# 96 more edge columns placed by one-hot matmuls, and 112 columns of the second list scattered earlier

**Profile.** The page is one execution under the profiler, slowest core; times in us unless marked ns, Lnnn a source line. Parts: engine busy times, 40 slices in busy tenths (PEclk is TensorE's granted clock), DMA queues, the critical chain, the costliest instruction groups (busy, mean ns, idle before and its releaser), DMA issues. The chain is left out here.

```text
span 6738.1 us, 108063 instructions
## 1 busy us (share of the span) xinstructions
PE 4895.4 (73%) x22434; PEld 3348.4 (50%) x22435; DVE 3367.3 (50%) x10508; ACT 1501.9 (22%) x3455; POOL 4343.6 (64%) x4476
## 2 busy tenths in 40 slices
PE   5678877777776409999516888887788787833992
PEld 3453266666665409999413333333433333323992
DVE  7687666666665811111025555554555555463115
ACT  0005634444443105555200000000000000001551
POOL 5777477777776567777765777777377777702003
PEclk7759989999998559999756566666765666555996
DMA  4100044444446331111033333334333333442113
GB/s 147 36 1 1 7 104 105 107 106 105 107 106 89 115 112 37 37 37 37 19 107 108 105 105 104 104 105 101 99 105 104 105 105 105 102 128 78 36 36 123
DMA packets 312125, 569.27 MB, mean 84 GB/s; under 512 B 102616, under 2 KB 207410, under 8 KB 310592
## 3 DMA queue, kind: packets, MB, share of 16 engines
q0 software_dynamic: 192496, 409.66, 24.0%
q1 hardware_dynamic: 96048, 136.12, 5.9%
q10 hardware_dynamic: 23328, 21.24, 0.9%
HBM read 469.64 MB, written 97.06 MB: 84 GB/s over the span
## 5 line engine op out<-in xcount | busy, mean ns | idle before, releaser
L518 POOL DMA_INDIRECT all_big<-table,all_big x2784 | 2677.2, 962 | 1043.6 <-issue 846.2
L746 PE MATMUL conv_ps_o<-all_big 128*128 128x256 f32 x3520 | 1802.6, 624 | 444.4 <-DMA all_big<-table,all_big 206.4
L746 PEld LDWEIGHTS conv_ps_o<-all_big 128*128 128x128 f32 x3520 | 808.3, 282 | 1438.1 <-DVE all_big L757 1132.9
L766 DVE TENSOR_TENSOR all_big<-all_big,conv_ps_o 128x256 f32 x1760 | 741.4, 421 | 1095.8 <-PE conv_ps_o L746 992.2
L192 POOL DMA_INDIRECT list_b<-first_place_b x831 | 802.4, 966 | 303.3 <-issue 261.0
L192 POOL DMA_INDIRECT list_a<-all_big x545 | 554.2, 1017 | 216.5 <-issue 171.1
L588 PE MATMUL att_ps_o<-all_big 128*128 128x256 f32 x2048 | 534.2, 408 | 42.6 <-DVE all_denom L642 41.2
L757 DVE TENSOR_SCALAR all_big<-all_lane_row,all_big 128x128 f32<-128x128 f32 x1760 | 526.4, 299 | 14.3 <-issue 14.2
L1188 POOL DMA_INDIRECT all_big<-results,all_out_gather x150 | 161.3, 1076 | 523.6 <-PEq L1885 437.7
L588 PEld LDWEIGHTS att_ps_o<-all_big 128*128 128x128 f32 x2048 | 403.3, 208 | 98.3 <-DVE all_denom L642 45.0
L602 PE MATMUL att_ps_a<-all_ident_h,all_big 128*128 128x128 bf16 x1024 | 232.4, 227 | 264.4 <-DMA all_big<-table,all_big 234.3
(11 more groups left out here) (301 smaller groups left out, 6429.8 us busy)
## 6 DMA issues: line engine op xcount, KB each, us to landing
all_big<-table,all_big POOLq DMA_INDIRECT x2784, 2.7
slots<-pre_zeros SPq DMA_DIRECT2D x1, 13568.0 KB
ea_x<-slots SPq DMA_DIRECT2D x106, 128.0 KB
results<-ea_y ACTq DMA_DIRECT2D x106, 128.0 KB
list_b<-first_place_b POOLq DMA_INDIRECT x831, 3.2
table<-all_big SPq DMA_DIRECT2D x50, 256.0 KB
list_a<-all_big POOLq DMA_INDIRECT x545
all_big<-in_e0w SPq DMA_DIRECT2D x1, 8192.0 KB
```

What stands on the lines that cost most here:

```text
L518: pool.indirect_dma_start(out=rows[s][:, j, :], out_offset=None, in_=table, in_offset=bass.IndirectOffsetOnAxis(ap=records[:, u * G + j, 0 ...
L746: ins = nc.tensor.matmul(ps_o[p][:], onehot[p][:, j, :], rows[s][:, j, :], start=j == 0, stop=j == G - 1)
L766: v.tensor_tensor(acc, acc, ps_o[s % 2][:], ALU.add).then_inc(s_acc, 1)
```

**Old kernel.**

| what | before |
|---|---|
| three runs, median | 6740.27 us (6738.75 to 6744.51) |
| the profiled execution's own time | 6739.8 us |
| its span in the profile | 6738.1 us |
| last one-hot matmuls in the preparation | about 830 us |
| first gather of attention | 843.4 us |
| last expert tile taken by VectorE, first expert stage | 3289.9 us |
| last list_b column issued by GpSimd | 3441.2 us |

**Reference program.**

```python
edge_index = jnp.stack([src, dst])
x = x + _L0_gnn_ref(_layernorm(x), edge_index, ...)      # attention: row = src, sums by row
x = x + _L0_ffn_ref(_layernorm(x)[None], ...)[0]         # 8 experts, top 2
x = x + _L1_gnn_ref(_layernorm(x), edge_index, ...)      # two convolutions: sums by dst
x = x + _L1_ffn_ref(_layernorm(x)[None], ...)[0]         # 8 experts, top 1

# attention                                  # convolution
row, col = indices[0], indices[1]            msg = h[src] * norm[:, None]
v = leaky_relu(a1[row] + a2[col])            out = segment_sum(msg, dst)
ev = exp(v - segment_max(v, row)[row])
out = segment_sum((ev / s[row])[:, None] * h[col], row)
```

**Patch.** The columns placed by one-hot matmuls go from 286 to 382 (`XP`, the columns of list_a that GpSimd scatters, from 544 to 448, and `WIDTHS` so that a chunk begins there). Behind its list_a columns GpSimd waits for the places of list_b and scatters the first 112 columns (`FIRST`) into list_b, still in the preparation. While the first mixture is routed it scatters the next 96, as many as before, and in the first expert stage the remaining 623 instead of 735.

```diff
-WIDTHS = (64, 224, 256, 256, 32)
+WIDTHS = (64, 192, 192, 256, 128)
...
-XP = 544
+XP = 448
 XN = EC - XP
...
-EARLY = 96
+FIRST = 112
+EARLY = FIRST + 96
...
         s_sent = [cx.sem(f"sent{h}") for h in range(2)]
+        s_second = [cx.sem(f"second{h}") for h in range(2)]
...
             scatter_edges(pool, [*range(XP), EC], place_a, m.list_a, s_sent, s_pass, r.s_places)
+            pool.wait_ge(r.s_places, 2 * CHUNKS)
+            pool.sem_inc(s_pass, 1)
+            scatter_edges(pool, range(FIRST), m.place_b, m.list_b, s_second, s_pass, None)
...
-            scatter_edges(pool, range(EARLY), m.place_b, m.list_b, s_early, s_pass, None)
+            scatter_edges(pool, range(FIRST, EARLY), m.place_b, m.list_b, s_early, s_pass, None)
             scatter_rows(pool, m.slots, xs, idx, 2, s_xs, s_sent, s_pass)
```

**Outcome.** Run time went down by 0.67%.

| what | before | after |
|---|---|---|
| median (four runs each) | 6740.08 us | 6696.82 us (6691.26 to 6697.78) |
| span of the profiled execution | 6738.1 us | 6696.1 us |
| first one-hot column made, last one made | 533.0, 827.3 us | 535.8, 928.8 us |
| first gather of attention | 843.4 us | 944.9 us |
| first row scattered to the experts while routing | 2363.5 us | 2469.8 us |

The ratio of after to before is 0.9933, with a 95% interval of 0.9916 to 0.995: the change makes the kernel 0.7% faster.

The account below looks back on a forecast made before the run. It took the one-hot matmuls to end the preparation last and GpSimd's list_b scatter to end the first expert stage last: 6740 + 99 - 143 = 6696 us, between 6687 and 6709 us, with 0.93 for faster.

Parts of the forecast that it names:

- The added one-hot columns cost 99 us, all on the path: Late preparation, one-hot matmul loop ending last: 96 added columns at 1.028 us add 99 us, ending near 929 us.
- the 4 us allowed for the new chunks: Preparation, ranking: chunks of 192, 192 and 128 share the same work; nothing put down, give or take 4 us.
- 143 us come off the expert stage: First expert stage, GpSimd ending last: 112 list_b columns go, nearly 143 us off the path, scatter ending near 3298 us.
- GpSimd's extra columns in the preparation are free: Preparation: 16 columns more on GpSimd, some 20 us, ending near 800 us, before the matmuls near 929 us.
- The price of a column, taken from the expert stage: GpSimd's scatter: 1.276 us per column, from 118 steps in the expert stage, used for the preparation too.
- A fall of the TensorE clock could turn it round: One-hot loop: clock 1.00 to 0.50, added columns about 1.9 us each, 183 us, total 6781 us; given little, slower 0.03.

**Why the prediction was right.**

The kernel takes 6696.8 us instead of 6740.1 us because GpSimd's scatter into list_b held up the end of the first expert stage by about 150 us (150.8 us from the last expert tile to the last column) with no other engine at work, and 112 of its columns now run in the preparation. That stage, from the first row sent to the experts to the next stage, shrank by 144.8 us; the preparation grew by 101.5 us.

**The added one-hot columns cost 99 us, all on the path: right.** From the first to the last column made, the loop grew from 294.3 to 393.0 us, that is 98.7 us for 96 columns, 1.028 us each. It started 2.8 us later as well, within the 4 us allowed for the new chunks and the rest ahead of it. With the 96 added one-hot columns alone, and no list_b column moved, the kernel took 6842.7 us, against 6738.3 us for the kernel before.

**143 us come off the expert stage: right.** There the later of two ends counts, the last list_b column and the last expert tile. The last column followed the last tile by 150.8 us before and by 6.7 us after, so GpSimd still sets the end and 112 columns at 1.276 us each came off in full. With 160 columns instead of 112 moved, GpSimd idled for 58 us at the end, the tile ended the stage, and the kernel took 6689.3 us. The stage was 10.2 us shorter than with 112: the remaining 6.7 us and a cheaper end of the stage were the last that GpSimd had to give there.

**GpSimd's extra columns in the preparation are free: right.** The prediction had GpSimd end near 800 us and the matmuls near 929 us; they ended at 802.6 and 931.5 us. The price of a column, taken from the expert stage, was too low: beside the one-hot loop the 112 columns took GpSimd 1.386 us each, against 1.276 us. That hid behind the matmuls. Nor did the scatter slow the loop: it took 393.0 us here, and 393.1 us in the kernel with the one-hot columns alone, where GpSimd was done at 646.1 us.

**A fall of the TensorE clock could turn it round: it did not happen.** The granted clock was 1.00 in every stretch of the loop up to 930 us, added columns included. What the added columns would cost at 0.50 is an estimate that no run tested (and its sum, 6740 + 183 - 143, gives 6780 us and not 6781).

**The agreement to 1 us is partly luck.** The stretch from attention to the first row sent grew by 4.8 us and the rest of the kernel shrank by 3.5 us; neither was forecast. The rest took 3286.0 to 3291.4 us over all profiles, two of them of the kernel before, so its 3.5 us are scatter. The 4.8 us lie mostly in attention, which took 1355.9 and 1357.3 us before, and 1357.9 to 1365.0 us in six kernels with a changed preparation; whether that is scatter is open.

**What the prediction did not see: the 96 one-hot columns earned nothing that can be told from scatter.** It charged 99 us for them without asking what would happen without them. With only the 112 list_b columns moved and 286 one-hot columns as before, the kernel took 6702.0 us, 36 us less than the kernel before beside it; the whole change gave 43 us, and the intervals of the two ratios overlap. GpSimd then ends the preparation, and attention starts at 944.9 us, the same as with 382 one-hot columns. One worker's overrun is exchanged for the other's: in the changed kernel GpSimd idles for 142 us while the matmuls finish. Splitting the work so that both end together, at 314 one-hot columns, with 90 list_b columns in the preparation and 28 more in a wait of 37 us while routing, gave 6636.6 us; 318 one-hot columns gave 6625.1 us (the kernel before took 6738.3 and 6735.1 us beside them; the two splits are not told apart).

**What to carry to other kernels.**

Where two engines share a stage, write down when each ends and what a unit of work costs it: a unit taken from the later one counts only until the other becomes the last, and the best split is where both end together. A unit moved to another stage is worth the difference between the two stages' overhangs, so look for a stage where that engine idles before paying another engine to make room for it. Charge also the end of the stage itself, which costs differently behind different engines.

**What the runs showed of the hardware.**

**The end of a stage costs more behind GpSimd's indirect DMAs than behind VectorE.** From the end of the last scattered column to the next stage's first instruction it took 12.1, 10.7 and 10.4 us in three preparations and 7.4 us in the expert stage; from the end of VectorE's last instruction it took 1.7 us where the matmuls were last, and 2.9 us where the last expert tile was. The landing is a small part: with the 112 list_b columns moved alone, GpSimd's last columns in the preparation landed 2.1 us from their issue, and the last packets on its queue moved before 925 us, 11 us ahead of the next stage's first instruction at 935.8 us. The Trainium skill, "DMA: Bandwidth & Descriptors", section "Anatomy of one DMA — SWDGE (gpsimd) path", puts the fixed cost of such a DMA at about 2.0 us, most of it the receipt from memory. The 2.1 us agree with that. What the rest of the time is spent on, no run here shows.

**GpSimd issues columns more slowly beside the one-hot loop, and the loop keeps its pace.** Timeline of GpSimd in the kernel after, beside the one-hot loop and then alone at the end of the expert stage:

```profile
668.44 1.04 POOL L193 DMA_INDIRECT list_b<-first_place_b  x1 [0.30 <-issue]
669.78 0.96 POOL L193 DMA_INDIRECT list_b<-first_place_b  x1 [0.30 <-issue]
671.04 1.20 POOL L193 DMA_INDIRECT list_b<-first_place_b  x1 [0.30 <-issue]
...
3399.34 0.95 POOL L193 DMA_INDIRECT list_b<-first_place_b  x1 [0.30 <-issue]
3400.60 0.96 POOL L193 DMA_INDIRECT list_b<-first_place_b  x1 [0.31 <-issue]
```

The issue of a column takes 0.96 us alone, and 0.96, 1.20 and 1.04 us in turn beside the loop. On the other side VectorE's 128x1024 one-hot took 0.64 us at times, where it mostly took 0.49 us. Timeline of VectorE in the kernel before:

```profile
771.30 0.64 DVE L1512 TENSOR_SCALAR all_big<-all_big,pre_to_tile 128x1024 f16<-128x1024 f16 x1 [0.15 <-PE pre_moved L1358]
...
772.46 0.48 DVE L1512 TENSOR_SCALAR all_big<-all_big,pre_to_tile 128x1024 f16<-128x1024 f16 x1 [0.36 <-PE pre_moved L1358]
```

The Trainium skill, "SBUF — State Buffer", section "Who interferes with whom", says that VectorE's `tensor_scalar` can enter a mode that locks GpSimd out of a shared port pair, and that whichever came first makes the other wait. The trace agrees in that single instructions of both are longer (1.20 against 0.96 us, 0.64 against 0.49 us); no run here shows which mode VectorE was in, or that VectorE rather than another engine of the loop is the cause. In the kernel before, 58 of the 236 one-hots of that size made while GpSimd was scattering took over 0.55 us, and none of the 50 made after it; in the kernel after it was 2 of 258. The loop as a whole lost nothing by it: a column took 1.03 us with GpSimd at work and without.
